# A four-layer graph network on one core: the first layer's Horner terms made as rows, the attention's statistics moved ahead

**Trace summary.** How to read it: one execution, slowest core, us unless ns; L and a number is a source line. 1 busy time by engine, 2 the same in 40 slices (tenths; PEclk the granted TensorE clock), 3 DMA queues, 4 the chain that set the end, 5 groups by cost and what they waited for, 6 DMA issues and landing times. The chain is left out here.

```text
span 1153.6 us, 16500 instructions
## 1 busy us (share of the span) xinstructions
PE 1049.9 (91%) x5405; PEld 873.3 (76%) x5405; DVE 842.3 (73%) x2098; ACT 592.4 (51%) x1158; POOL 84.7 (7%) x98
## 2 busy tenths in 40 slices
PE   5899999999999999996799888989998998999896
PEld 5777878777877777785688536868987996898685
DVE  6745767677776776767988677568877887686877
ACT  2333535253525344433445674576677668563854
POOL 0002020201102020202000001100010010000000
PEclk9999999999999999998799998999999999999988
DMA  7000000000000000000020100000010010001001
GB/s 192 10 1 1 1 0 0 0 0 0 0 0 0 0 0 0 1 0 1 1 64 0 11 0 1 1 0 1 1 38 1 1 38 1 1 1 37 1 1 37
DMA packets 27556, 12.74 MB, mean 11 GB/s; under 512 B 7152, under 2 KB 26480, under 8 KB 27504
## 3 DMA queue, kind: packets, MB, share of 16 engines
q1 hardware_dynamic: 27504, 12.09, 4.1%
HBM read 7.89 MB, written 4.19 MB: 10 GB/s over the span
## 5 line engine op out<-in xcount | busy, mean ns | idle before, releaser
L872 DVE TENSOR_TENSOR Y<-bank_a,Y 128x512 f32<-128x512 f32 x48 | 33.1, 689 | 87.9 <-PE bank_a L44 87.9
L1593 ACT ACTIVATE Y<-bank_a,gate_bias 128x512 f32<-128x512 f32 (+2 forms) x156 | 76.2, 566 | 34.2 <-PE bank_a L1730 33.9
L745 ACT ACTIVATE Y<-Y,neg_max 128x512 f32<-128x512 f32 x64 | 46.1, 721 | 79.2 <-DVE neg_max L913 77.1
L1593 ACT ACTIVATE Y<-bank_b,gate_bias 128x512 f32<-128x512 f32 (+2 forms) x156 | 76.0, 566 | 13.5 <-PE bank_b L1730 12.9
L1599 ACT ACTIVATE Y<-s_c 128x512 f32<-128x512 f32 (+2 forms) x88 | 45.5, 517 | 61.7 <-DVE s_c L1864 44.9
L169 POOL TENSOR_TENSOR ln_rstd<-ln_var,pow_half 128x8 f32<-128x8 f32 (+1 forms) x24 | 39.4, 1642 | 505.2 <-DVE ln_var L163 505.2
L177 ACT ACTIVATE Y<-X,ln_shift,ln_rstd 128x128 f32 (+1 forms) x128 | 51.0, 481 | 34.9 <-POOL ln_shift L171 34.9
L576 PE MATMUL bank_b<-ident,Y 128*128 128x128 f32 x320 | 48.0, 288 | 15.4 <-DVE Y L933 8.3
L576 PE MATMUL bank_a<-ident,Y 128*128 128x128 f32 x384 | 54.5, 278 | 5.6 <-ACT Y L177 2.5
L42 PE MATMUL bank_a<-x_t_hi,R_hi 128*128 128x512 f32 x144 | 57.1, 397 | 0.0
L44 PE MATMUL bank_a<-x_t_hi,R_lo 128*128 128x512 f32 x144 | 57.0, 396 | 0.0
(11 more groups left out here) (420 smaller groups left out, 3241.4 us busy)
## 6 DMA issues: line engine op xcount, KB each, us to landing
X<-in_x_dram SPq DMA_DIRECT2D x16, 256.0 KB, 4.0
out_dram<-X SPq DMA_DIRECT2D x16, 256.0 KB, 2.6
adj_rows<-in_adj_dram SPq DMA_DIRECT2D x1, 1024.0 KB, 6.0
Y<-in_L_gnn_Whh_dram SPq DMA_DIRECT2D x1, 768.0 KB, 8.1
w_raw<-in_L_gnn_W_dram SPq DMA_DIRECT2D x2, 128.0 KB, 2.2
wg_raw<-in_L_gnn_Wg_dram SPq DMA_DIRECT2D x2, 64.0 KB, 2.1
bg_raw<-in_L_gnn_bg_dram SPq DMA_DIRECT2D x2, 64.0 KB, 2.8
w_raw<-in_L_gnn_w_dram SPq DMA_DIRECT2D x1, 64.0 KB, 5.2
```

The source lines that it names most:

```text
L745: act.activation(probs[:, nt, :], scores[:, nt, :], ACT.Exp, bias=neg_max[:, b, nt:nt + 1], scale=-1.0, accum_out=row_sum[:, b, nt:nt + 1] ...
L1593: act.activation(dst, src, ACT.Tanh if g == CELL else ACT.Sigmoid, bias=gate_bias[:, p - 1, g:g + 1]).then_inc(s.gates_read, 1)
```

**Timings so far.**

| what | value |
|---|---|
| median of 3 runs (range) | 1152.77 us (1152.21 to 1153.19) |
| profiled execution's own time, span | 1155.55 us, 1153.6 us |
| granted PE clock, mean | 0.972 |
| PE busy over the span | 1049.9 us (91%) |
| DVE busy over the span | 842.3 us (73%) |
| ACT busy over the span | 592.4 us (51%) |
| setup, up to the first transpose of turn 0 | 53.67 us |
| turns 0 to 7 end, last turn (attention alone) begins | about 522 us |
| POOL's ln_rstd of the same step, two turns | 285.71 and 346.89 us: 61.2 us a turn |

**Computes.**

```python
def _L0_gnn_ref(x, adj_mx, alpha_train, w, d, fc_in_w, fc_in_b, vt):
    x0 = x
    h = einsum('bnd,ed->bne', x, fc_in_w) + fc_in_b
    alph = sigmoid(alpha_train)[:, None]
    w_eff = w * clip(d, 0, 1) @ w.T
    dt = 1 / 8
    for _ in range(8):
        ax = einsum('nm,bmd->bnd', adj_mx, h)
        h = h + dt * (alph * 0.5 * (ax - h) + h @ w_eff - h + x0)
    return h

def _L1_gnn_ref(inputs, graph, W, b_lin, b):
    h = einsum('bnc,cd->bnd', inputs, W) + b_lin
    scores = einsum('bnd,bmd->bnm', h, h) * graph
    scores = where(scores == 0.0, -1e16, scores)
    return einsum('bnm,bmd->bnd', softmax(scores, axis=2), h) + b
```

**Change tried.**

- In the setup the bias of each group is made as rows: `fcb_cols` is a 128-wide copy of a column, `r_bias` grows from one column to 128 for each k, and the row sums of M and M^2 are taken out of PSUM by eight small reductions.
- The three groups are made with nodes on partitions: x_t is the weight and the R of three groups are 384 moving columns of one product (8 fills of 9 matmuls a turn). The 24 transposes of groups a turn go away. The bias is added in two DVE instructions a fill.
- M^3 is the weight and the rows of both batches are 256 moving columns (two stages, 4 fills of 12 matmuls each). Sums, high and low parts are made in tiles of 256. G_0 is added to X by itself.
- ln1's statistics of pair i are taken at the end of turn i, not at the start of turn i+1. The last transposes of the attention's output, and their addition, move into the next turn, after the first half of the powers. `in_transposes` comes ahead of the second half of the powers. In the last turn `keep_warm` goes from 24 to 8 and stands after `in_transposes`.
- POOL and ACT take ln0's next scales and rows earlier, x0's rounding later.

```diff
-                def g_term(i, j):
-                    stage = SPLIT - 1 - j
-                    for b in range(PAIR):
...
-                        for q in range(SPLIT):
-                            last = split_matmul(pe, bank[:, :], R[:, SPLIT * j + q, :], x_t[:, q, b, :],
-                                                q == 0, stage == 0 and q == SPLIT - 1)
-                        if stage:
-                            pe.wait_ge(a_drained, A * i + f - 2 + A_BANKS + 1)
-                            for k in range(KT):
-                                last = split_matmul(pe, bank[:, :], g_rows[:, b, k, :], m_t[3][:, k, :], False, k == KT - 1)
+                def g_products(i, nts):
+                    for nt in nts:
+                        for b in range(PAIR):
+                            bank = a_slot(i, G_FILL + PAIR * nt + b)[:, 0:SPLIT * D].rearrange("p (j d) -> p j d", j=SPLIT)
+                            for q in range(SPLIT):
+                                if nt == 0 and q > 0:
+                                    pe.wait_ge(a_drained, A * i + 1 + 2 * b + q + A_BANKS + 1)
+                                last = split_matmul(pe, bank, x_t[:, q, b, nt * P:(nt + 1) * P], R[:, q:STEPS + 1:SPLIT, :],
+                                                    q == 0, q == SPLIT - 1)
+                            last.then_inc(a_filled, 1)
+
+                def horner(i, stage, nts):
+                    y = by_stage[stage].view("p k b d -> p k (b d)")
+                    for nt in nts:
+                        bank = a_slot(i, Y_FILL + KT * stage + nt)
+                        for k in range(KT):
+                            if nt == 0:
+                                pe.wait_ge(y_lo, Y_TILES * i + KT * stage + k + 1)
+                            last = split_matmul(pe, bank[:, 0:PAIR * D], m_t[3][:, k, nt * P:(nt + 1) * P], y[:, k, :], k == 0, k == KT - 1)
                         last.then_inc(a_filled, 1)
-                def g_transposes(i, j):
...
-                        transpose_tiles(bank, [g_full[:, b, k * P:(k + 1) * P] for k in range(KT)]).then_inc(a_filled, 1)
...
                     if final:
                         pe.wait_ge(a_drained, A * i + A_BANKS)
                         adj_transposes(range(0, A_BANKS))
+                    if two:
+                        out_transposes(j - 1, 1)
+                    if one:
+                        in_transposes(j)
+                    if zero:
+                        m_powers(i, 1)
+                    if final:
                         pe.wait_ge(o_drained, PAIR * j + 1)
-                        keep_warm(pe, bank_out, ident, 24)
-                    if zero:
-                        m_powers(i, 1)
-                    if one:
-                        in_transposes(j)
+                        keep_warm(pe, bank_out, ident, 8)
...
                     if zero:
-                        g_term(i, 2)
+                        g_products(i, (0,))
                     if one:
                         h_transposes(j)
-                    if zero:
-                        g_transposes(i, 2)
-                    if one:
                         score(j, 0)
                     if zero:
-                        g_term(i, 1)
+                        g_products(i, (1, 2, 3))
                     if one:
                         probs_transposes(j, 0)
-                    if zero:
-                        g_transposes(i, 1)
-                    if one:
                         score(j, 1)
+                    if zero:
+                        horner(i, 0, range(KT))
...
+                def add_bias(i, nts):
+                    for nt in nts:
+                        for b in range(PAIR):
+                            f = G_FILL + PAIR * nt + b
+                            dve.wait_ge(a_filled, A * i + f + 1)
+                            terms = banks_0[A_BANK[f]][:, 0:SPLIT * D].rearrange("p (j d) -> p j d", j=SPLIT)
+                            dve.tensor_tensor(g_upper[:, nt, b, :], terms[:, 2, :], bias_rows[:, nt, 2, :], ALU.add)
+                            dve.tensor_tensor(g_lower[:, :, nt, b, :], terms[:, 0:2, :], bias_rows[:, nt, 0:2, :], ALU.add).then_inc(a_drained, 1)
...
                 def turn(i, zero, one, ahead, two):
                     j = i - 1
                     final = not zero
-                    if one:
-                        dve.wait_ge(a_drained, A * i + A_BANKS)
-                        ln1.statistics(dve, X, j, j)
...
                     if zero:
-                        residual(i)
+                        residual(i, range(KT - 1, KT))
+                        dve.wait_ge(a_drained, A * (i + 1) + A_BANKS)
+                        ln1.statistics(dve, X, i, i)
```

More of the change, by code:

```diff
@@ L217, in phase_a @@
         x0 = sb_split(ctx, "x0", [P, KT, PAIR, D])
+        bias_rows = g_bias.rearrange("p a n -> p (a n)").rearrange("p (k j d) -> p k j d", k=KT, j=SPLIT)
         ln0 = Norm(sb, ctx, sem, passed, "ln0", rows, KT)
@@ L248, in phase_a @@
             v1 = sb(tmp, "v1", [P, D])
-            powers = sb(tmp, "powers", [P, STEPS + 1, 2 * D + 1])
+            powers = sb(tmp, "powers", [P, STEPS + 1, 3 * D])
+            fcb_cols = sb(tmp, "fcb_cols", [P, P])
+            u_cols = sb(tmp, "u_cols", [P, 2, KT])
             r_sum = sb(tmp, "r_sum", [P, STEPS + 1, D])
-            r_bias = sb(tmp, "r_bias", [P, STEPS + 1])
+            r_bias = sb(tmp, "r_bias", [P, STEPS + 1, D])
             m_rows = sb(tmp, "m_rows", [P, KT, N])
@@ L262, in phase_a @@
             m_filled, m_hi, m_drained = sem("m_filled"), sem("m_hi"), sem("m_drained")
-            u_filled, link_s, r_hi = sem("u_filled"), sem("setup_link"), sem("r_hi")
-            r_full, w_hi = sem("r_full"), sem("w_l1_hi")
+            u_filled, link_s = sem("u_filled"), sem("setup_link")
+            r_full = sem("r_full")
             SMALL = 5 * 16
@@ L335, in v_round @@
                     pe.matmul(bank[:, D:2 * D], fc_raw[:, :], v_i, start=True, stop=True)
-                    pe.matmul(bank[:, 2 * D:2 * D + 1], v_i, fcb_col[:, :], start=True, stop=True).then_inc(v_filled, 1)
+                    pe.matmul(bank[:, 2 * D:3 * D], fcb_cols[:, :], v_i, start=True, stop=True).then_inc(v_filled, 1)
                 def m_fill(f):
@@ L404, in _ @@
                         dve.tensor_scalar(wd_t[:, :], bank_b[2][:, 0:D], d_col[:, 0:1], None, ALU.mult).then_inc(v_drained, 1)
+                dve.wait_ge(small_in, SMALL)
+                dve.tensor_scalar(fcb_cols[:, :], ones_f[:, :], fcb_col[:, 0:1], None, ALU.mult)
                 dve.wait_ge(v_filled, 2)
@@ L464, in _ @@
                         dve.wait_ge(u_filled, 1)
[L465 to L468, removed]
-                        link(last)
[L470 to L473, removed]
+                        for q in range(2):
+                            for nt in range(KT):
+                                cols = slice(nt * P, (nt + 1) * P)
+                                last = dve.tensor_tensor_reduce(scratch[:, q, cols], bank_b[2 + q][:, cols], ident[:, :], 1.0, 0.0,
+                                                                ALU.mult, ALU.add, u_cols[:, q, nt:nt + 1])
+                        link(last)
+                        for q in (1, 2):
+                            for nt in range(KT):
+                                last = dve.scalar_tensor_tensor(bias_rows[:, nt, :, :], r_bias[:, q:STEPS + 1:SPLIT, :], u_cols[:, q - 1, nt:nt + 1],
+                                                                r_bias[:, 0:STEPS + 1:SPLIT, :] if q == 1 else bias_rows[:, nt, :, :],
+                                                                ALU.mult, ALU.add)
+                            link(last)
                     if f == 2 * KT + 1:
-                        dve.wait_ge(r_hi, 1)
+                        dve.wait_ge(setup_hi, KT + 2)
                         dve.tensor_tensor(R.lo[:, :, :], r_sum[:, :, :], as_f32(R.hi[:, :, :]), ALU.subtract)
@@ L481, in phase_a @@
         x_t = sb_split(ctx, "x_t", [P, SPLIT, PAIR, N])
-        g_rows = sb_split(ctx, "g_rows", [P, PAIR, KT, D])
+        g_lower = sb(ctx, "g_lower", [P, 2, KT, PAIR, D])
+        g_upper = g_full.rearrange("p a n -> p (a n)").rearrange("p (k b d) -> p k b d", k=KT, b=PAIR)
+        y_sums = (g_upper, g_lower[:, 1, :, :, :])
+        by_stage = (x0, x_t[:, 0, :, :].view("p b n -> p (b n)").view("p (k b d) -> p k b d", k=KT, b=PAIR))
         hn_t = sb_split(ctx, "hn_t", [P, PAIR, N])
@@ L509, in phase_a @@
         has_xb, has_neg, has_mask, has_probs = sem("has_xb"), sem("has_neg"), sem("has_mask"), sem("has_probs")
+        y_hi, y_lo, g0_added = sem("y_hi"), sem("y_lo"), sem("g0_added")
         has_inv, o_filled, o_drained = sem("has_inv"), sem("out_filled"), sem("out_drained")
-        A, A_BANKS, A_SPLITS = 18, 3, 10
+        A, A_BANKS, A_SPLITS = 22, 3, 6
+        G_FILL, Y_FILL = 6, 14
```

(144 more changed lines are left out.)

31 lines of the change are left out of this document (11 added, 20 removed).

**After the run.** New time over old: 0.9713, so faster.

The kernel after takes 1119.8 us (median of four runs, 1119.25 to 1121.75); the kernel before took 1152.98 us beside it. The ratio is 0.9713, 95% interval 0.9696 to 0.973: 33 us, or 2.9%, faster.

What follows compares the result with a forecast made beforehand. The prediction took TensorE to bound the turns: 1152.8 us less 17 for work, 9 for waits and 2 for the last turn, plus 4 for setup, gave about 1129 us, range 1118 to 1142.

Steps and rivals of the forecast that it cites:

- TensorE bounds the turns: First two layers' turns: TensorE, busy 63.28 of 66 us against VectorE's 49.40, sets the time.
- Work: TensorE's products and transposes in a turn: 2.6 us of transposes saved, 0.5 us overhead added; net 2.1 us, 17 in eight turns.
- Waits: TensorE's idle gaps, mainly before output transposes (0.78 us) and projection (0.97): 1.3 us a turn won, 9 in seven turns.
- New waits ahead of the M^3 products: M^3 products needing low parts of 256-column tiles: some new waits, already allowed for in the 1.3 us a turn won.
- Setup: Before the turns: VectorE makes wider bias terms and drains late, an estimated 4 us lost.
- Last turn: Begins with its statistics done: 2 us won, after what the shorter warming may cost in clock.
- The way to the other side: VectorE's small instructions make TensorE wait 3 us at each M^3 stage, 6 a turn; about 1160 us; slower given 0.06.

**Why the prediction came out on the right side and 9 us too high.**

The main cause: the kernel is bound by TensorE's instruction stream in the turns of the first two layers, and the change shortened a middle turn from 61.18 to 56.39 us in two ways of equal size. It took 2.4 us of work out of the stream (57.23 to 54.87 us, by starts of instructions), and 2.4 us of waits from between its pieces (3.95 to 1.52 us). The two forms of the first layer's groups (features on partitions, or rows) and the two orders of instructions were crossed:

| | old order | new order |
|---|---|---|
| old groups | 1152.98 us, turn 61.18 | ratio 0.9878, turn 58.74 |
| groups as rows | ratio 0.9938, turn 60.24 | ratio 0.9713, turn 56.39 |

The ratios are to the kernel before. The cell of rows in the old order has ScalarE make the first layer's next rows right behind the exponentials, as the kernel before does; made a few instructions later, the same kernel took 1.0153 of the time before. In times of the kernel before the order alone gives 14 us, the rows alone 7 us, and both 33 us: 12 us come only together (by the middle turns 1.4 us each, 10 us in seven). The intervals of the ratios are about 3 us wide to each side, so this share is known only roughly.

- **TensorE bounds the turns: right.** With 24 transposes a turn that nobody needs put into the kernel after, a turn grew by 2.6 us, which is 24 x 0.109, and the time by 18 to 20 us. VectorE, at 48.19 busy of 56.39 us, absorbed none of it.
- **Work, predicted at 2.1 us a turn and 17 us in all: right, slightly low at 2.4 and 19.** The matmuls of 384 columns were put at 0.18 us and those of 256 at 0.12; they cost 0.177 and 0.118 to 0.120. The cost goes with the columns, so 168 narrow matmuls cost only 0.3 us more than 102 wide ones, and the 24 transposes that went saved 2.6. The Trainium skill, "VectorE: DVE Perf Modes", in its section on the TRN2 errata, gives a matmul max(60, 6 + columns) cycles at 2.4 GHz; the estimate by it is 0.216, 0.163 and 0.109 us for 512, 384 and 256 columns. The trace has 0.2335, 0.177 and 0.118: the shape agrees, the level is 8 to 9% higher, and the measurement decides.
- **Waits, predicted at 1.3 us a turn and 9 us in all: the step that missed.** They fell by 2.4 us in a middle turn and, by the starts, by 14.6 us over the seven turns. I took the idle time that the profile lists (2.7 us in 66) for all the waiting there was, where the starts of the instructions show 4.0 us in a turn. And I credited only part of two waits that I had seen, the copy ahead of the output's transposes and the low parts ahead of the projection, and not at all the third: the 0.88 us in which a bank of the products with M and M^2 stayed full because VectorE took the attention's statistics first. The Trainium skill, "Perfetto Trace Analysis", section "Identifying the Most-Contended Engine", says that TensorE's busy share is no good measure of how close a kernel is to its limit, because pipelined instructions look smaller in the trace. The trace agrees: busy time stood at 91% of the span before and after.
- **That the statistics ahead are what makes the new order work** was not in the prediction, which counted the waits one by one. With the statistics alone put back, the input transposes wait 1.38 us for their rows, a turn takes 58.73 us, and almost half of the gain is gone (ratio 0.9845).
- **New waits ahead of the M^3 products: the place was wrong.** They idle 2.0 us in the whole kernel, all of it in turn 0, and in a middle turn not at all. The new wait is ahead of the second batch's scores, 0.97 us listed and 1.13 by starts, where 8 of the old transposes used to stand between the transposed probabilities and the scores; before, the scores waited for nothing, and the product with the probabilities behind them for 0.26 us.
- **Why part of it comes only together.** In the old form with the new order the statistics start as the next turn does, since two whole residual tiles are added just ahead of them, and the input transposes still wait 0.72 us. In the rows form three of four residual tiles are added earlier, the statistics start 1.46 us ahead of the turn, and that wait is zero. The order removes 2.4 us of waits from the old form and 3.9 us from the rows form. In either order the rows form adds some 1.4 us of waits ahead of the scores (4.0 to 5.4 us a turn in the old one); in the new order alone it takes as much away (1.5 us before and after). Turn 1 of the kernel after bears this out: there the statistics start 0.76 us behind the turn's first transposes, and the input transposes wait 1.73 us. This reading is from the traces; no run varied the residual by itself.
- **Setup, put at 4 us lost: it was 1.3 us** (53.67 to 54.97). VectorE's busy time in the setup grew by 3.7 us (37.9 to 41.6), but 2.4 us of that went into time in which it had been idle, in part waiting for ScalarE.
- **Last turn, put at 2 us won: 1.0 us.** Turn 0, which has no attention to fill its waits, won 1.6 us and not the 2.4 us of work: the M^3 products wait 1.14 and 0.94 us there.
- **The way to the other side, VectorE's small instructions letting TensorE wait 3 us at each M^3 stage: did not happen.** VectorE took 3.6 us more a turn, as predicted (3.5), and TensorE waited for none of it at the M^3 stages of a middle turn.

The sum as it was: 31.6 us in turns 1 to 7, 1.6 in turn 0 and 1.0 in the last turn, less 1.3 in the setup, is 32.9 us. Against the 24 us of the prediction the waits of turns 1 to 7 are 5.6 us more, the setup 2.7 and the work some 2 us; turn 0's waits and the last turn take 1.8 us of that back. So part of the miss, the setup's, was a lost time that did not come, and has nothing to do with the waits.

**What to carry to other kernels.**

When one engine's instruction stream sets the time, add up starts, not busy time: a price for each shape times its count, and take the rest as waits. The idle column showed two thirds of them here. Splitting products into narrower ones is nearly free where the cost goes with the columns, as it did here from 512 to 256, and a layout that makes its output the way the next product needs it saves the transposes in full. Where two jobs share the engines, look at what stands in front of each hand-over on the helper engines: moving 3.2 us of work on a half-idle ScalarE by a few instructions cost some 25 us of kernel time.

**What was unexpected in the hardware.**

- The place of one 3.17 us block on ScalarE, just before or just after its 2.55 us of idle time, moved the kernel from 1146.7 to 1172.9 us (ratios 0.9938 and 1.0153), since it recurs in each middle turn: 60.24 against 64.4 us.
- Of those 4.2 us, 2.7 are the longer wait and 1.5 the clock. After 3.70 us of TensorE idle the distance of 512-column matmuls went from 0.2335 to 0.43 us, that is from the upper level of 2.4 GHz to 1.2 (granted clock 0.50 from 328 to 330 us), for seven matmuls, and came back while TensorE was working. It did not fall at once: the first matmuls after the wait still stood 0.23 to 0.33 us apart. In the other kernels, whose waits in a middle turn were at most 1.45 us, its granted clock was 1.00.
